# Counts per bin on one engine, a sort in two halves of the columns, and table rows with their transposes one block ahead

**Profile.** One profiled execution on the slowest core, in us unless ns is written; L12 is line 12 of the kernel. 1 busy time (PEld: TensorE's weight loads), 2 busy tenths in 40 slices (PEclk: granted clock), 3 DMA queues, 4 the chain that ended last, 5 costly groups with the idle time before them and its releaser, 6 DMA issues.

```text
span 2001.5 us, 26096 instructions
## 1 busy us (share of the span) xinstructions
PE 1405.5 (70%) x6292; PEld 1038.8 (52%) x6293; DVE 1395.9 (70%) x2993; ACT 562.2 (28%) x1144; POOL 946.7 (47%) x868
## 2 busy tenths in 40 slices
PE   0046654578787787777786878778861449999997
PEld 0034433456575565666565666656640126666665
DVE  8998883577787777778686787877767424455445
ACT  7723334222232322223232222223300012222221
POOL 0000017777777777777777777777705000000000
PEclk9997775677777877678787786777776669999999
DMA  5001113333333333333333333333714010000000
GB/s 160 0 19 40 40 38 90 99 98 98 97 93 99 97 98 96 97 97 93 99 95 95 99 96 99 94 96 96 88 14 128 0 47 11 21 21 15 17 21 23
DMA packets 71447, 141.38 MB, mean 71 GB/s; under 512 B 17032, under 2 KB 43974, under 8 KB 71366
## 3 DMA queue, kind: packets, MB, share of 16 engines
q0 software_dynamic: 39936, 110.81, 21.9%
q1 hardware_dynamic: 31430, 29.82, 4.6%
HBM read 127.51 MB, written 13.06 MB: 70 GB/s over the span
## 4 chain that ended last, share of the span: by engine, by line
issue 38%; POOL 37%; DVE 11%; PE 11%; DMA 1%; ACT 1%; DVEq 0%; POOLq 0%; ACTq 0%
POOL rows_x L412 36%; PE ps L687 4%; PE ps L599 4%; DVE arena_a L918 3%; DVE arena_a L919 3%; PE ps L651 1%; DMA rows_x<-h_table,idx 1%; DVE arena_a L879 1%; DVE arena_a L1084 1%; POOL arena_a L429 1%; PE ps L607 1%; ACT arena_b L484 1%; DVE arena_b L1017 0%; DVE rows_x L1068 0%; POOL r L433 0%
## 5 line engine op out<-in xcount | busy, mean ns | idle before, releaser
L412 POOL DMA_INDIRECT rows_x<-h_table,idx x832 | 905.8, 1089 | 545.3 <-issue 543.2
L687 PE MATMUL ps<-rows_x,arena_b 128*128 128x260 f32 x1664 | 598.8, 518 | 93.3 <-DVE rows_x L1068 48.3
L687 PEld LDWEIGHTS ps<-rows_x,arena_b 128*128 128x128 f32 x1664 | 391.4, 254 | 217.6 <-DVE arena_a L1084 78.6
L1084 DVE TENSOR_TENSOR arena_a<-arena_a,ps 128x260 f32 x832 | 351.0, 422 | 126.4 <-PE ps L687 38.9
L1068 DVE TENSOR_TENSOR rows_x<-rows_x 128x1024 f32<-128x1024 f32 x208 | 253.9, 1227 | 44.8 <-issue 34.0
L651 PEld LDWEIGHTS ps<-hl,arena_b 128*128 128x128 f32 x1664 | 238.6, 217 | 18.2 <-issue 9.9
L651 PE MATMUL ps<-hl,arena_b 128*128 x1664 | 231.9, 265 | 1.9 <-ACT arena_b L507 1.2
L433 POOL TENSOR_TENSOR r<-ve,half_col 128x4 f32<-128x4 f32 (+1 forms) x13 | 12.7, 978 | 439.7 <-DVE ve L1255 439.7
L505 ACT ACTIVATE arena_b<-ps,minus_n 128x512 f32<-128x512 f32 x208 | 141.1, 678 | 275.8 <-PE ps L641 275.8
L781 PE MATMUL ps<-arena_a,arena_b 128*128 128x512 f32 (+1 forms) x416 | 174.0, 576 | 1.3 <-ACT arena_a L563 1.2
L790 PE MATMUL ps<-arena_b,arena_a 128*128 128x256 f32 x784 | 172.7, 381 | 0.5 <-ACT arena_a L568 0.5
(11 more groups left out here) (238 smaller groups left out, 1316.6 us busy)
## 6 DMA issues: line engine op xcount, KB each, us to landing
rows_x<-h_table,idx POOLq DMA_INDIRECT x832
h_table<-arena_b SPq DMA_DIRECT2D x50, 130.0 KB, 1.9
rows_x<-in_x_dram SPq DMA_DIRECT2D x1, 6144.0 KB
out_dram<-arena_b SPq DMA_DIRECT2D x12, 512.0 KB, 2.9
rows_x<-in_x_dram SPq DMA_DIRECT2D x1, 4864.0 KB
arena_b<-in_L_ffn_W_dram SPq DMA_DIRECT2D x4, 512.0 KB, 5.4
rows_x<-in_x_dram SPq DMA_DIRECT2D x1, 1280.0 KB, 6.1
arena_a<-in_src_dram SPq DMA_DIRECT2D x1, 390.5 KB, 3.2
```

The lines of the kernel that those rows point to most:

```text
L412: pool.indirect_dma_start(out=rows[:, u, t, :], out_offset=None, in_=h_table, in_offset=bass.IndirectOffsetOnAxis(ap=idx[:, u, t:t + 1], a ...
L687: pe.matmul(ps[:, 4 + t % 4, 0:HW], onehot[:, q // 2 % 2, t % BATCH, :], rows[:, u, t, :], start=True, stop=True).then_inc(s_sum, 1)
L1084: dve.tensor_tensor(where, where, ps[:, 4 + t % 4, 0:HW], ALU.add).then_inc(s_add, 1)
```

**Timings so far.**

| | before |
|---|---|
| median of 3 runs | 2004.0 us (2002.38 to 2011.26) |
| profiled execution: its time, its span | 2003.56 us, 2001.5 us |
| VectorE busy, TensorE busy, GpSimd busy, ScalarE busy, of the span | 70%, 70%, 47%, 28% |
| VectorE's cuts (L879), 24 in 0 to 260 us | 23.2 us |
| VectorE waiting for key transposes ahead of L964, 30 to 292 us | 12.8 us |
| granted TensorE clock, 140 to 300 us, slices of 20 us | 0.53 to 0.90 of full |
| first gather on GpSimd in the chain of waits | 294.51 us |
| share of GpSimd's gathers (L412) in the chain of waits | 36% |

**Computes.**

```python
edge_index = jnp.stack([src, dst])
x = x + _L0_gnn_ref(_layernorm(x), edge_index, W, a_l, a_r)
x = x + _L0_ffn_ref(_layernorm(x)[None], Wr, br, W1, b1, W2, b2, gamma, beta)[0]

def _L0_gnn_ref(x, edge, W, a_l, a_r):
    h = (x @ W).reshape(N, H, F)                  # N 6250, H 4 heads, F 64
    h_l, h_r = (a_l * h).sum(-1), (a_r * h).sum(-1)
    row, col = edge
    e = leaky_relu(h_l[row] + h_r[col], 0.2)
    ex = exp(e - segment_max(e, row)[row])
    att = ex / maximum(segment_sum(ex, row)[row], 1e-16)
    return segment_sum(att[:, :, None] * h[col], row).reshape(N, H * F)
```

**Modification.** All 48 counts go to ScalarE. VectorE packs its keys and sorts the left half of the columns (45 stages) before it waits for the counts, then the right half, and merges the two in ten stages. The statistics of `x` are used in the second step across the partitions instead of the first. A table row's transposes are issued one block ahead; the table rows begin in the second step, and the pairs are spread differently over the steps.

```diff
-    CUTS_ACT = CUTS // 2
+    CUTS_ACT = CUTS
...
             normalise(0, 0)
+            normalise(1, 1)
             with act.Fori(0, BINS // 2) as i:
                 for u in range(2):
                     b = i * 2 + u
                     act.wait_ge(s_xhp, b + 1)
                     act.activation(xh_t[:, u, :, :].rearrange("p k n -> p (k n)"), ps[:, 4 + u, 0:D], ACT.Copy).then_inc(s_xht, 1)
-                    normalise(b + 1, 1 - u)
+                    normalise(b + 2, u)
                     act.wait_ge(s_h, b + 1)
...
+            def turn_rows(b, u):
+                pe.wait_ge(s_xh, b + 1)
+                for k in range(KD):
+                    last = pe.transpose(ps[:, 4 + u, k * P:(k + 1) * P], xh[:, u, k * P:(k + 1) * P], ident[:, :])
+                last.then_inc(s_xhp, 1)
+
             def table_rows(lo, hi):
                 with pe.Fori(lo, hi) as i:
                     for u in range(2):
                         b = i * 2 + u
-                        pe.wait_ge(s_xh, b + 1)
-                        for k in range(KD):
-                            last = pe.transpose(ps[:, 4 + u, k * P:(k + 1) * P], xh[:, u, k * P:(k + 1) * P], ident[:, :])
-                        last.then_inc(s_xhp, 1)
+                        turn_rows(b + 1, 1 - u)
                         pe.wait_ge(s_xht, b + 1)
                         pe.wait_ge(s_hcopy, i * 4)
...
                 n = turn_keys(sort_buffer(q, 0), n, 0, (0, 1))
-                if q == 1:
-                    pe.wait_ge(s_wx, 1)
-                elif q >= 4:
-                    table_rows(done, done + 1)
-                    done += 1
+                if q >= 3:
+                    ahead = done + (1 if q < 5 else 2)
+                    table_rows(done, ahead)
+                    done = ahead
                 n = turn_keys(sort_buffer(q, 1), n, 2, (1, 0))
-                ahead = min(done + 3, BINS // 2) if q < LOG_P else BINS // 2
-                table_rows(done, ahead)
-                done = ahead
+                if q >= 2:
+                    if q == 2:
+                        pe.wait_ge(s_wx, 1)
+                        turn_rows(0, 0)
+                    ahead = min(done + 3, BINS // 2) if q < LOG_P else BINS // 2
+                    table_rows(done, ahead)
+                    done = ahead
...
-            for k in range(CUTS_ACT, CUTS):
-                dve.wait_ge(s_dve, own.value)
-                own.add(dve.tensor_scalar(key_b[:, 0:DUMMY_AT], src_i[:, 0:DUMMY_AT], float((k + 1) * P), 0.0, ALU.is_ge, ALU.add,
-                                          accum_out=at_least[:, 1 + k:2 + k]))
...
+            def sort_half(half):
+                at = slice(half * (SN // 2), (half + 1) * (SN // 2))
+                now, then = key_a[:, at], key_b[:, at]
+                for k in range(1, LOG_SN):
+                    now, then = row_stages(k, now, then)
...
             pack_keys(0, DUMMY_AT)
+            sort_half(0)
             dve.wait_ge(s_w, 16 * LD_W)
...
             pack_keys(DUMMY_AT, SN)
-            now, then = key_a, key_b
-            for k in range(1, LOG_SN + 1):
...
+            sort_half(1)
+            now, then = (key_a, key_b) if LOG_SN * (LOG_SN - 1) // 2 % 2 == 0 else (key_b, key_a)
+            now, then = row_stages(LOG_SN, now, then)
...
-                if q == 1:
+                if q == 2:
                     inverse_std_x()
```

More of the change, by code:

```diff
@@ L876, in _, with lower_upper, row_stages @@
             own.add(dve.memset(ends_g[:, 0:1], -1.0))
-            for k in range(CUTS_ACT, CUTS):
-                dve.wait_ge(s_dve, own.value)
-                own.add(dve.tensor_scalar(key_b[:, 0:DUMMY_AT], src_i[:, 0:DUMMY_AT], float((k + 1) * P), 0.0, ALU.is_ge, ALU.add,
-                                          accum_out=at_least[:, 1 + k:2 + k]))
             dve.wait_ge(s_dve, own.value)
             dve.sem_inc(s_cnt, 1)
+            def lower_upper(to_lo, to_hi, lo, hi):
+                own.add(dve.tensor_tensor(to_lo, lo, hi, ALU.min))
+                own.add(dve.tensor_tensor(to_hi, lo, hi, ALU.max))
+            def row_stages(k, now, then):
+                n = 1 << k
+                v, w = (a.rearrange("p (g n) -> p g n", n=n) for a in (now, then))
+                lower_upper(w[:, :, 0:n // 2], w[:, :, n - 1:n // 2 - 1:-1], v[:, :, 0:n // 2], v[:, :, n - 1:n // 2 - 1:-1])
+                dve.wait_ge(s_dve, own.value)
+                now, then = then, now
+                for j in range(k - 2, -1, -1):
+                    v, w = (a.rearrange("p (g t d) -> p g t d", t=2, d=1 << j) for a in (now, then))
+                    lower_upper(w[:, :, 0, :], w[:, :, 1, :], v[:, :, 0, :], v[:, :, 1, :])
+                    dve.wait_ge(s_dve, own.value)
+                    now, then = then, now
+                return now, then
+            def sort_half(half):
[3 more added lines that the diff above has]
+                    now, then = row_stages(k, now, then)
             def pack_keys(lo, hi):
@@ L913, in _ @@
             pack_keys(DUMMY_AT, SN)
-            def lower_upper(to_lo, to_hi, lo, hi):
-                own.add(dve.tensor_tensor(to_lo, lo, hi, ALU.min))
-                own.add(dve.tensor_tensor(to_hi, lo, hi, ALU.max))
-            now, then = key_a, key_b
-            for k in range(1, LOG_SN + 1):
[L923 to L932, removed]
+            sort_half(1)
+            now, then = (key_a, key_b) if LOG_SN * (LOG_SN - 1) // 2 % 2 == 0 else (key_b, key_a)
+            now, then = row_stages(LOG_SN, now, then)
             def keys_ready():
```

**Forecast.** VectorE was taken to set the end up to the first gather at 294 us. The count gained nothing, the table rows 1 to 2 us, the gather loop only shifted: 2004 - 1 = 2003 us, range 1995 to 2011.

**After the run.** New time over old: 0.9968, so close to no change.

| | before | after |
|---|---|---|
| median of 19 runs each | 2006.04 us (1999.82 to 2011.48) | 1999.94 us (1995.57 to 2002.21) |
| ratio, with its 95% interval | | 0.9968 (0.9958 to 0.9978) |
| profiled execution, its span | 2001.5 us | 1995.7 us |
| sort inside the partitions ends | 114.9 us | 105.3 us |
| first gather starts | 294.5 us | 278.1 us |

The kernel is 6.1 us faster, 0.3%. The spans differ by 5.8 us, so the profiled executions show the same gain. It has three parts: the first gather starts 16.4 us earlier, the gather loop (first to last start) takes 1170.8 instead of 1158.0 us, 12.8 us longer, and what follows takes 2.2 us less.

A forecast was written before the change was run, and what follows sets the result against it.

The forecast's parts named there:

- two terms: Before the first gather: the count, forecast to leave the sort's end at 114.9 us, and the table rows, 1 to 2 us gained.
- a third, forecast as nothing: The gather loop, behind the changed part: forecast only to shift, with no change of its length.
- The count: Sort inside the partitions: 48 ScalarE counts of 1.12 us end near 61.4 us; VectorE waits; sort ends at 114.9 us again.
- The table rows: Steps across the partitions: transposing earlier and spreading pairs differently together gain 1 to 2 us.
- the chain from row to row: Table rows: product 1.16 us, ScalarE's eviction, copy of next transposes, next product 0.78 us after eviction began; unchanged by earlier transposing.
- The strongest way to slower: Steps across partitions: two pairs take 11.8 us at TensorE's lower clock, delaying key transposes; ends near 2015 us; slower: 0.12.
- the 0.6 us a call: Table rows transposed a block ahead: only the first row of each call gains, about 0.6 us.
- The gather loop behind it only shifts: Gather loop after the first gather: it moves with its start and keeps its length.
- the rival: Gather loop: a higher clock before it lowers its own, 12 us longer; 17 fills ahead give about 2005 us; no chance given.

**Why the prediction was right in its time and wrong in its terms.**

The forecast was no change, 2003 us in a range of 1995 to 2011; the kernel took 1999.94 us, a gain of 6.1 us. That the number was near is luck: two terms that were too small by some 15 us together met a third, forecast as nothing, that gave 12 to 13 back. Had the loop kept its length, the time would have been about 1987 us (1999.94 - 12.8, an estimate), below the range.

**Main cause of the outcome.** The change brings the first gather forward by 16.4 us (294.5 to 278.1 us in the traces), and the gather loop, 1158.0 us before, takes 1170.8 us after. GpSimd issues its 832 gathers back to back, 0.30 us apart, so the loop is longer only by gathers that are lengthened: over 1.5 us took 113 before and 134 after, and 108 and 129 of these ran beside VectorE's two long instructions with both operands in SBUF. With those instructions cut to a few columns in both kernels, the changed one was 18.4 us faster (1878.45 against 1896.83 us) and both loops took 1051 to 1053 us. The 6.1 us are what the collisions left of a lead of 16 to 18.

**The count, the step that was mis-sized.** The prediction added 0.933 us of a count and 0.188 us of its accumulator read to 1.12 us, had 48 of them end at 61.4 us, and concluded that VectorE would wait some 12 us and the sort end at 114.9 us, as before. The two overlap: starts of counts are 0.93 us apart, 48 took 44.7 us, VectorE waited 3.0 us, and the sort ended at 105.3 us. The wait that fell away, some 9 us, is nearly all of the 9.6 us between the two ends. The rest of that sum held: half stages of 0.79 us, and with half of the counts back on VectorE the sort ended at 126.9 us, where the same durations gave 126, at a price of some 20 us. The starts of the counts stood in the trace before the change, 0.93 us apart; busy times of two instructions were added without looking at them.

**The table rows: chain right, effect too small.** That transposing a block ahead leaves the chain from row to row as it was, since ScalarE evicts first, held: 2.05 and 2.15 us from product to product in turn, against 2.05 and 2.14 at the same clock before. But "1 to 2 us gained" in the steps across the partitions was about 7: VectorE's waits for key transposes fell from 18.1 to 10.9 us. What the forecast left out is that the change moves the clock: it was 0.84 to 1.00 in 140 to 260 us, against 0.53 to 0.90, and only 3 of the 50 table-row products on TensorE took over 1.8 us, against 21. The strongest way to slower, two pairs at the lower clock in the short stretches, did not come: the longest of those waits went from 4.1 to 1.5 us. With the transposes put back in their own block, and VectorE's long loop instructions cut, it came in part: 12 slow products, a wait of 4.7 us, 15.2 us of waits in total and the first gather 4.0 us later. So the later beginning and the other spread of the pairs gave some 3 to 8 us (the kernel before had 18.1 us of waits in one profile and 22.8 in another), and by that one profile the transposes ahead some 3 to 4 us, against the 0.6 us a call that the forecast had for them. The time of that kernel does not show it (1877.22 us against 1878.45 with the transposes ahead; the intervals leave about 7 us), and why the clock stayed up was not tested further.

**"The gather loop behind it only shifts": failed.** It was taken as a constant because no line of it was changed. It is 832 gathers of 0.95 + 0.30 us, 1040 us, and 118 to 133 us of stretching, of which 11 to 13 us stayed when VectorE's two long instructions were cut; the rest depends on how the two engines' instructions fall on each other. Delays of 7.2 and 20.3 us ahead of the loop, nothing else changed, made it 1159.5 and 1173.5 us. That the loop pays with a lower granted clock (0.74 against 0.77) for the higher one ahead of it was the rival; the delay of 20.3 us, with TensorE idle, should then have brought the time to about 2005 us, and by its ratio to the kernel before it came to 2020.6. What selects the pattern stays open. The clock inside the loop is not ruled out: it was 0.77 in the two shorter loops and 0.74 and 0.76 in the two longer ones, as a cause or as a consequence. Each loop length is from one profile.

**What to carry to other kernels.**

Before two busy times of an engine are added up, look at the starts of the next instructions: a record of 0.19 us can lie wholly under its neighbour, and 48 times that is 9 us. A loop that no line of a change touches is still not a constant, if one engine in it is blocked by another's instructions: split its length into the back-to-back part and the stretched part, and put the stretched part into the range. To learn whether a gain upstream is lost downstream, take the contention away in both kernels and compare those two; here 6 us became 18.

**What the runs showed of the hardware.**

- ScalarE's read of its accumulator (0.19 us) overlaps the instruction behind it: 48 counts of 0.93 us with 48 reads took 44.7 us.
- A gather issued by GpSimd is 0.95 us, and 1.97 us when it starts 0.07 us behind a VectorE product of 1.23 us with two SBUF operands. The VectorE instruction itself is hardly lengthened (1.21 to 1.29 us over both loops). An addition with one operand in PSUM leaves the gather at 0.95 us. At the loop's start a gather took 3.38 us beside two VectorE instructions with a single tensor operand, of 2.05 and 1.87 us, so two operands in SBUF are not the only case.
- Over all gathers of both traces, a product that starts about 0.1 us into a gather lengthens nothing, and one that starts 1.0 to 1.2 us after a gather's start lengthens the next, in the median, by 0.8 to 1.0 us. The rows read as if the gather needed what VectorE holds at one point near its start, and waited there until VectorE is done.
- Cutting these instructions took 113 to 134 gathers above 1.5 us down to 5, and the loop from 1158 to 1171 us down to 1051 to 1053 us. The Trainium skill, page "SBUF — State Buffer", section "SBUF: two separate sides", calls the shared pair of ports an exclusive lock that one side keeps for a whole instruction. For VectorE these traces agree (1.02 us of stretch behind a 1.23 us product); a gather does not keep it through its own 0.95 us, since products that started inside one were held up by 0.08 us at most.
